# The routing mask of an expert layer: repeated by transfers and copied by ScalarE in place of spreading products

**Profile.** The page is one execution under the profiler, slowest core; times in us unless marked ns, Lnnn a source line. Parts: engine busy times, 40 slices in busy tenths (PEclk is TensorE's granted clock), DMA queues, the critical chain, the costliest instruction groups (busy, mean ns, idle before and its releaser), DMA issues.

```text
span 407.8 us, 6942 instructions
## 1 busy us (share of the span) xinstructions
PE 379.6 (93%) x2274; PEld 329.9 (81%) x2274; DVE 298.3 (73%) x604; ACT 223.0 (55%) x447; POOL 183.5 (45%) x207
## 2 busy tenths in 40 slices
PE   6798999999989898699999999999999999999995
PEld 6687889999889797578788878888788888888885
DVE  5689688798688866777677767676877666666664
ACT  4789876567755545455645454444453444545440
POOL 5978443613662113655434245543354353544410
PEclk9999999999999999999999999999999999999999
DMA  5911111110000100222222221222332343323101
GB/s 128 311 32 53 49 21 41 51 45 2 0 10 20 20 6 2 78 79 79 79 77 57 74 80 39 78 79 83 94 94 80 114 131 90 105 82 112 40 0 51
DMA packets 20818, 27.16 MB, mean 67 GB/s; under 512 B 10928, under 2 KB 13616, under 8 KB 20784
## 3 DMA queue, kind: packets, MB, share of 16 engines
q1 hardware_dynamic: 20784, 26.73, 22.8%
HBM read 24.36 MB, written 1.05 MB: 62 GB/s over the span
## 4 chain that ended last, share of the span: by engine, by line
PE 53%; DVE 3%; issue 2%; POOL 1%; ACT 1%; DVEq 0%; ACTq 0%; POOLq 0%
PE bank L1344 15%; PE bank L1346 15%; PE bank L1345 15%; PE bank L1241 1%; PE bank L1264 1%; PE bank L1222 1%; PE bank L1202 1%; PE bank L1463 1%; POOL wl L586 1%; PE bank L1433 1%; DVE t_t L1036 1%; DVE h_t L1053 1%; DVE t_t L1029 1%; PE bank L1428 1%; DVE hl L1058 0%
## 5 line engine op out<-in xcount | busy, mean ns | idle before, releaser
L586 POOL TENSOR_TENSOR wl<-wraw,wh 128x768 fp32r<-128x768 f32 x48 | 88.9, 1851 | 102.3 <-DVE hl L1058 102.3
L1344 PE MATMUL bank<-xh,wh 128*128 128x512 f32 (+1 forms) x280 | 105.5, 377 | 2.5 <-DVE t_t L1029 2.3
L1346 PE MATMUL bank<-xh,wl 128*128 128x512 f32 (+1 forms) x280 | 99.9, 357 | 0.0
L1345 PE MATMUL bank<-xl,wh 128*128 128x512 f32 (+1 forms) x280 | 99.8, 357 | 0.0
L687 ACT ACTIVATE hh<-h_t 128x512 fp32r<-128x512 f32 (+1 forms) x72 | 40.3, 559 | 90.5 <-DVE h_t L1053 79.4
L1058 DVE TENSOR_TENSOR hl<-h_t,hh 128x512 fp32r<-128x512 f32 (+1 forms) x72 | 45.6, 633 | 24.7 <-ACT hh L687 24.5
L1029 DVE SCALAR_TENSOR_TENSOR t_t<-s_t,bank 128x512 f32<-128x512 f32 (+1 forms) x72 | 42.9, 596 | 24.8 <-ACT s_t L831 24.5
L1344 PEld LDWEIGHTS bank<-xh,wh 128*128 128x128 f32 x280 | 52.8, 189 | 10.0 <-issue 2.8
L1346 PEld LDWEIGHTS bank<-xh,wl 128*128 128x128 f32 x280 | 52.7, 188 | 7.9
L1345 PEld LDWEIGHTS bank<-xl,wh 128*128 128x128 f32 x280 | 52.9, 189 | 6.8
L1344 PE MATMUL bank<-hh,wh 128*128 128x512 f32 (+1 forms) x140 | 50.0, 357 | 2.1 <-DVE hl L1058 2.0
(11 more groups left out here) (121 smaller groups left out, 579.8 us busy)
## 6 DMA issues: line engine op xcount, KB each, us to landing
wraw<-w SPq DMA_DIRECT2D x54, 384.0 KB, 3.1
kbd<-khl SPq DMA_DIRECT2D x80, 8.0 KB
out<-x SPq DMA_DIRECT2D x8, 128.0 KB, 2.4
kbd<-khl SPq DMA_DIRECT2D x40, 16.0 KB
x<-x_in SPq DMA_DIRECT2D x2, 256.0 KB, 3.7
ctx_v<-ctx_in SPq DMA_DIRECT2D x2, 256.0 KB, 6.5
x<-x_in SPq DMA_DIRECT2D x1, 512.0 KB, 5.8
ot<-sel_in SPq DMA_DIRECT2D x1, 512.0 KB, 5.3
```

The lines of the kernel that those rows point to most:

```text
L586: ops.tensor_tensor(wl[:, slot, :], src, wh[:, slot, :].bitcast(F32), ALU.subtract).then_inc(F.w_split, 1)
L1344: nc.tensor.matmul(o, wh[:, slot, w_sl], rh, start=first, stop=False, skip_group_check=reopened)
L1345: nc.tensor.matmul(o, wh[:, slot, w_sl], rl, start=False, stop=False, skip_group_check=reopened)
L1346: return nc.tensor.matmul(o, wl[:, slot, w_sl], rh, start=False, stop=stop, skip_group_check=reopened)
```

**Timings so far.**

| what | value |
|---|---|
| time, median of 3 executions | 410.05 us (409.54 to 410.12) |
| the profiled execution, first to last instruction (span) | 407.8 us |
| TensorE busy | 379.6 us, 93% |
| VectorE busy | 298.3 us, 73% |
| ScalarE busy | 223.0 us, 55% |
| GpSimd busy | 183.5 us, 45% |
| DMA, all queues | 27.16 MB, mean 67 GB/s |

**Computes.**

```python
x = x + tanh(g_xattn[0]) * attention0(layernorm(x), ctx, ctx)
x = x + tanh(g_ffn[0]) * ffn0(layernorm(x), ...)            # 704 hidden features
x = x + tanh(g_xattn[1]) * attention1(layernorm(x), ctx, ctx, Wc, bc)
h_in = layernorm(x)
router_logits = h_in @ gate_w.T                             # T x 32
masked_w = softmax over the top 8, zero elsewhere           # T x 32
g = einsum('th,eih->tei', h_in, w_gate_proj)
u = einsum('th,eih->tei', h_in, w_up_proj)
h = silu(g) * u * masked_w[:, :, None]
x = x + tanh(g_ffn[1]) * einsum('tei,ehi->th', h, w_down_proj)
```

**Patch.** The transposed weights are copied from the bank into a tile of 32 rows by ScalarE (`route_out`, ahead of the step's tanh). Four transfers repeat four of its rows over 32 rows each into one of two buffers of 128x512 (`move_mask`), and ScalarE copies the buffer into the mask's bank (`fill_mask`), behind the tanh of the step in which the mask changes. In the first expert step the last quarter is taken out ahead of the copy and of the rounding. The selection matrix, its load and copy, the split of the weights, the clearing and the spreading products are left out.

```diff
+MASK_AT = tuple(F0 + h * MC + (5 if q == 0 else 3 * q + 3) for h in range(2) for q in range(QUADS))[:-1]
...
-        sel = sb("sel", [P, QUADS * P], F32R)
-        wts = sb("wts", [P, 2, BLK], F32R)
+        wt = sb("wt", [EXPERTS, 2, BLK])
+        msk = sb("msk", [P, 2, BLK])
...
-            sp.dma_start(sel_raw, sel_in).then_inc(R.sel_loaded, 16)
+            def move_mask(j):
+                h, q = divmod(j, QUADS)
+                if q == 0:
+                    sp.wait_ge(R.wt_out, h + 1)
+                if j >= 2:
+                    sp.wait_ge(R.mask_ready, j - 1)
+                for e in range(EPQ):
+                    row = q * EPQ + e
+                    sp.dma_start(msk[32 * e:32 * e + 32, j % 2, :], wt[row:row + 1, h, :].unsqueeze(1).to_broadcast([1, 32, BLK])
+                                 ).then_inc(R.mask_moved[j % 2], 16)
...
+                if i in MASK_AT:
+                    move_mask(MASK_AT.index(i))
                 load(i)
...
+            move_mask(2 * QUADS - 1)
             store(HT, TT)
...
-                if s == 4:
-                    ops.memset(wts[:].bitcast(F32), 0.0).then_inc(R.wt_zero, 1)
...
-                if n == 12:
-                    act.wait_ge(R.sel_loaded, 16)
-                    copy(sel[:], sel_raw).then_inc(R.sel_ready, 1)
...
-            def route_high(h):
+            def route_out(h):
                 act.wait_ge(R.wt_done, h + 1)
-                act.wait_ge(R.wt_zero, 1)
-                copy(wts[0:EXPERTS, h, :], bank[PB][0:EXPERTS, :]).then_inc(R.wt_hi, 1)
+                copy(wt[:, h, :], bank[PB][0:EXPERTS, :]).then_inc(R.wt_out, 1)
+
+            def fill_mask(s):
+                j = (s - MOE0) // CPQ
+                act.wait_ge(R.mask_moved[j % 2], 16 * EPQ * (j // 2 + 1))
+                if s > MOE0:
+                    act.wait_ge(F.weighed, s - MOE0)
+                copy(bank[MASK][:], msk[:, j % 2, :]).then_inc(R.mask_ready, 1)
...
             for s in range(STEPS):
+                if s - 2 in ROUTED:
+                    route_out(ROUTED.index(s - 2))
                 gate(s)
+                if s > MOE0 and (s - MOE0) % CPQ == 0:
+                    fill_mask(s)
                 if s - 1 in ROUTED:
                     route_exp(ROUTED.index(s - 1))
-                if s - 2 in ROUTED:
-                    route_high(ROUTED.index(s - 2))
...
+                if s == MOE0:
+                    take_out(QP - 1)
+                    fill_mask(s)
                 round_h(s)
...
-                if s and first(s):
+                if s and first(s) and s != MOE0:
                     take_out(pass_of(s) - 1)
...
             def weigh(s):
-                dve.wait_ge(R.spread_done, (pass_of(s) - QP) * QUADS + quad(s) + 1)
+                dve.wait_ge(R.mask_ready, (pass_of(s) - QP) * QUADS + quad(s) + 1)
...
-            def route_low(h):
-                dve.wait_ge(R.wt_hi, h + 1)
-                ops.tensor_tensor(wts[EXPERTS:2 * EXPERTS, h, :], bank[PB][0:EXPERTS, :],
-                                  wts[0:EXPERTS, h, :].bitcast(F32), ALU.subtract).then_inc(R.wt_lo, 1)
...
-            def spread(s):
-                h = pass_of(s) - QP
-                if quad(s) == 0:
-                    pe.wait_ge(R.sel_ready, 1)
-                    pe.wait_ge(R.wt_lo, h + 1)
-                if s > MOE0:
-                    pe.wait_ge(F.weighed, s - MOE0)
-                nc.tensor.matmul(bank[MASK][:], sel[:, quad(s) * P:(quad(s) + 1) * P], wts[:, h, :], start=True,
-                                 stop=True).then_inc(R.spread_done, 1)
```

More of the change, by code:

```diff
@@ L327, in __init__ @@
         self.wt_done = sem("r_wt_done")
[L328 to L333, removed]
+        self.wt_out = sem("r_wt_out")
+        self.mask_moved = [sem("r_mask_moved0"), sem("r_mask_moved1")]
+        self.mask_ready = sem("r_mask_ready")
         self.chain = sem("r_chain")
 def build(nc, x_in, ctx_t, ctx_in, g_xattn, g_ffn, w0, s_gate, s_up, s_down, wc_t, bc, gate_t, w1, ident_in,
-          kmask0, kmask1, sel_in, out):
+          kmask0, kmask1, out):
     with ExitStack() as stack:
@@ L414, in build @@
         esum = sb("esum", [P, HT])
-        sel_raw = ot[:].rearrange("p k n -> p (k n)")
-        sel = sb("sel", [P, QUADS * P], F32R)
-        wts = sb("wts", [P, 2, BLK], F32R)
+        wt = sb("wt", [EXPERTS, 2, BLK])
+        msk = sb("msk", [P, 2, BLK])
         bank = [stack.enter_context(nc.psum_tensor(f"bank{i}", [P, 512], F32)) for i in range(8)]
@@ L845, in take_out @@
                 if p < QP:
-                    act.wait_ge(R.sel_ready, 1)
                     act.wait_ge(sdt_ready, 1)
@@ L1134, in _ @@
                     split_h(s - 1)
-                if s - 2 in ROUTED:
-                    route_low(ROUTED.index(s - 2))
                 if s in START:
@@ L1176, in q_transposes @@
                     pe.wait_ge(A[0].sub_done, A[0].total)
+                if a.layer == 1 and t == HT:
+                    pe.wait_ge(R.wt_out, 1)
                 if a.layer == 1 and t > HT:
@@ L1394, in down @@
                     pe.wait_ge(A[1].xl_ready, TT)
-                    pe.wait_ge(R.wt_lo, 2)
+                    pe.wait_ge(R.wt_out, 2)
                 for h in range(KC):
@@ L1497, in _ @@
                     tick(k, n)
-                if s > MOE0 and (s - MOE0) % CPQ == 0:
-                    spread(s)
                 up(s)
-                if s == MOE0:
-                    spread(s)
                 if s and s not in BACK_AT:
@@ L1564 @@
         "kmask1": own_rows(4),
-        "sel_in": np.pad(np.tile(np.repeat(np.eye(EXPERTS, dtype=np.float32), 32, axis=1), (2, 1)),
-                         ((0, P - 2 * EXPERTS), (0, 0))),
     }
```

**Effect.** Change in run time: +6.5%.

The changed kernel takes 436.33 us (median of 5, 436.22 to 437.04) against 410.05 us before (409.54 to 410.13): 26.3 us longer, ratio 1.065 with a 95% interval of 1.0637 to 1.0663.

The account below looks back on a forecast made before the run. TensorE was taken as the limit in the expert steps, busy 114.05 of 116 us. From 410.05 us, 3.7 us for sixteen spreading products and 0.4 us at the first expert step went off: 406.0 us, range 404.4 to 408.6.

Parts of the forecast that it names:

- the landing of the transfers: First expert step: mask transfers land in 2.0 us, as the 64 KB identity's load; the step's product finishes near 175.5 us.
- issuing the four: First expert step: issuing the mask's four transfers adds about 0.5 us; the product finishes near 175.0 if they issue quickly.
- about three steps ahead of use, except the first: Expert steps: the mask's transfers start about three steps before use, except those of the first mask.
- the gain: On TensorE: sixteen spreading products at 0.23 us go, 3.7 us; 0.4 us more gained at the first expert step.
- the copies cost nothing: Expert steps: sixteen ScalarE copies, some 0.63 us each, one in three steps, counted as nothing because ScalarE is half idle.
- the way to the other side: Copies delay ScalarE's exponentials beside the second attention, 4.4 us; first transfers 1 us late: 411.3 us; slower by over 0.2%: 0.07.

Follow-up runs that it names:

- the kernel without transfers: Changed kernel with no mask moved; ScalarE still fills the mask's bank 16 times, from a context tile long there: 406.88 us, ratio 0.9929 to the kernel before.
- the early first masks: Changed kernel with the first mask of each half moved early, from context rows long there, each transfer still repeating one row: 415.46 us, ratio 1.0122.

**Why the prediction was wrong.**

The prediction was 406.0 us; the kernel takes 436.33 us. The main cause is the rate of the mask's transfers: each reads a single partition of SBUF with all its 32 packets, and four of them move 256 KB at some 26.6 GB/s. The first mask of each half, which TensorE's work soon needs, therefore came 11 to 12 us after its first issue, and TensorE stood 10.1 and 10.2 us. With nothing changed but the source, 32 different rows in place of one, the kernel took 412.95 us, 23.4 us less, with the same packets and bytes; with 32 different places in one partition it stayed at 438.33 us.

- **Failed: the landing of the transfers.** The prediction took 2.0 us to landing, from the load of the 64 KB identity, so that the first weighed product of the experts would be finished near 175.5 us. The size was the same, but that load comes from an input in the chip's main memory. The four transfers of the first mask landed 4.6, 6.4, 8.2 and 9.3 us after their issues (median of all 64: 7.6 us), and the product was finished at 185.1 us. With 32 source rows each of the four landed in 2.0 us, just as forecast: it is the single source partition that the price left out. The Trainium skill, page "SBUF — State Buffer", section "Door 1: The DMA port swizzle (why `[64,N]` ≈ `[32,N]`)", has bandwidth go by the number of the 16 SBUF ports that the partitions reach, and gives 27.6 GB/s, measured with 1 MiB, for partitions 0 to 3, which share one port. The trace agrees with 26.6 GB/s; an estimate by that page's figure would have been 256 KB at 27.6 GB/s, 9.5 us for a mask.
- **Failed: issuing the four.** About 0.5 us was counted, with no row given for it. It took 3.15 us, and 2.46 us with 32 source rows, where the product was finished at 177.9 us.
- **Failed: "about three steps ahead of use, except the first".** The forecast had only the first mask of all start late. The ninth mask, the first of the second half, is issued at 309.30 us behind a weight load that waits for the split of earlier weights, 1.7 us before ScalarE wants it. With transfers from 32 rows, TensorE still waits 2.76 and 2.65 us at the two first masks, where it waits 1.09 and 0 us in the kernel without transfers; that is 4.3 of the 6.1 us between the two (412.95 and 406.88 us). For the other masks the lead held little margin: in the second half three steps take some 12.2 us in the kernel without transfers, and a mask out of one partition takes 11 us.
- **Left out: what the long waits do behind them.** Behind the two 10 us waits TensorE ran at half its clock, with 12 and 13 products 0.43 us apart for 5.3 and 5.7 us, where 0.23 us each would make 2.8 and 3.0: some 5 us for both. Also, four more mask copies waited, 6.9 us in all (26.0 us less the two of 8.9 and 10.2 us), of which 3.3 us reached TensorE.
- **Right in kind, too large: the gain.** 3.7 us for sixteen spreading products at 0.23 us and 0.4 us at the first expert step were forecast, all on the bound engine. Without any transfer the kernel took 406.88 us against 409.74 us, a gain of 2.9 us. Held trace against trace, the seven products of the second half gave 1.8 us, somewhat over 0.23 us each, but the eight of the first half gave 0.1 us; in their stretch TensorE's idle time rose from 1.95 to 3.14 us. Whether those products did not bound the time, or the copies took it back, is open. The trace without transfers also ran at half clock from 166.5 to 170 us, which the trace before did not. That explains little: the executions with a mean clock of 1.00 took 409.71 us before and 406.57 us without transfers, 3.1 us apart.
- **Nearly right: the copies cost nothing.** In the second half of the kernel without transfers, TensorE is busy 98.90 of the 99 us from 297 to 396 with a 0.6 us copy in every third step. In the first half at most 1.7 us can be theirs, what the eight products did not give.
- **Wrong: the way to the other side.** It had 411.3 us, with 4.4 us lost by ScalarE's copies and transfers 1 us late. The copies lost at most 1.7 us, and the transfers were 10 us late, twice.

**What to carry to other kernels.**

Price a transfer by the partitions that it reads, not by its bytes alone: here 64 KB out of one partition took 7.6 us to land in the median, 4.6 us at the least, and the same 64 KB out of 32 took 2.6 us. A repetition over rows by transfers thus belongs where several steps hide it, and its first use, which nothing hides, decides; ask of every such use when it can be issued, the waits of the queue ahead of it included. Work taken off a full engine is worth its spacing between starts where the engine stays full, as in the second half here, and only as long as what replaces it is never late.

**What was not expected of the hardware.**

One thing was TensorE's clock. From the windows of the changed kernel (PEclk is the third number from the end):

```profile
205.00:297.00 92.00, 89.82 (x474) 76.26 (x474) 66.29 (x131) 49.74 (x94) 39.96 (x36) 1.00 0.65 85
...
322.00:330.00 8.00, 5.33 (x14) 4.26 (x15) 5.69 (x9) 3.61 (x6) 1.83 (x1) 0.50 0.75 70
```

The granted clock is 1.00, 2.4 GHz, in the steady stretch and 0.50, 1.2 GHz, in the window right behind the second wait, though TensorE had work again from 324.68. At 330.7 the spacing is 0.23 us again. One wait of 1.8 us, ahead of the first expert step, was followed by half clock from 166.7 to 170.1 in the trace of the changed kernel (a little later, from 167.4 to 167.9 on, with the early first masks and with 32 source rows) and not in that of the kernel before, which has the same wait at the same place; why is open. It need not be the change: six of the seven executions of the kernel before that ran beside the experiments had mean clocks of 0.989 to 0.995.

The issue itself also took longer: 0.59 us in the median for a mask's transfer, against 0.33 us for a weight load that finds its queue free (168.54). With 32 source rows it stayed at 0.59 us, so it is not the one partition that makes it. The fourth transfer of a mask, though, took 1.2 to 2.2 us to issue with one source partition and 0.59 us with 32.
